# Reordering the prologue of an eight-core transformer block: modulation weights in one transfer, rotary query products first, absorbed products in two groups of heads

### What is the reference?

```python
mod = (silu(c) @ wmod).reshape(1, 6, 1, -1)            # sa, ca, ga, sb, cb, gb
h = layernorm(x) * (1 + ca) + sa
q = rmsnorm(h @ wq_a.T) @ wq_b.T                       # 16 heads, 128 "nope" + 64 rotary
ckv = h @ wkv_a.T                                      # 64 latent + 64 rotary
kv, k_pe = rmsnorm(ckv[..., :64]), rope(ckv[..., 64:])
q_abs = einsum('bhsd,hdc->bhsc', q_nope, w_k)          # absorbed queries, 64 per head
scores = (q_abs @ kv.T + rope(q_pe) @ k_pe.T) * SCALE  # causal
attn = softmax(scores) @ kv                            # per head, latent
x = x + ga * (einsum('bhsc,hdc->bhsd', attn, w_v).reshape(s, -1) @ wo.T)
h = layernorm(x) * (1 + cb) + sb
x = x + gb * experts(h)                                # 8 experts, the best 2 per row
```

### Which lines change?

The diff touches seven places:

- The modulation weights of the first norm come in one transfer, and both halves are spread one after the other. The bias product runs ahead of the projection of the queries.
- The rotary query weights are loaded, and their products run, ahead of both foldings.
- Key projections and turned tokens alternate two tiles at a time.
- The absorbed products are split into heads 0 to 7 and 8 to 15, around the second folding and with banks of their own.
- The turns of query heads 8 to 15 come after the first score product; the copies of them are placed later too.
- The weights `wmod_b` and `wo` are each loaded in two parts, with semaphores of their own.
- VectorE, ScalarE and GpSimd get the matching order.

```diff
 @block.sync
-            sp.dma_start(wmod_a[:, :, HID:], wmod_a_d[:, :, HID:]).then_inc(ld["mod_ca"], 16)
+            sp.dma_start(wmod_a[:], wmod_a_d).then_inc(ld["mod_a"], 16)
...
-            sp.dma_start(wmod_a[:, :, 0:HID], wmod_a_d[:, :, 0:HID]).then_inc(ld["mod_sa"], 16)
...
-            sp.dma_start(kab[:], kab_d).then_inc(ld["kab"], 16)
-            folding_weights(0)
             sp.dma_start(wqp1[:], wqp1_d).then_inc(ld["wqp"], 16)
...
             sp.dma_start(rope_s[:], rope_d).then_inc(ld["rope"], 16)
+            sp.dma_start(kab[:], kab_d).then_inc(ld["kab"], 16)
+            folding_weights(0)
             folding_weights(1)
...
-            sp.dma_start(wmod_b[:], wmod_b_d).then_inc(ld["mod_b"], 16)
+            sp.dma_start(wmod_b[:, :, 0:HID], wmod_b_d[:, :, 0:HID]).then_inc(ld["mod_ga"], 16)
...
-            sp.dma_start(wo[:], wo_d).then_inc(ld["wo"], 16)
+            for g in range(2):
+                sp.dma_start(wo[:, 8 * g:8 * g + 8], wo_d[:, 8 * g:8 * g + 8]).then_inc(ld[f"wo{g}"], 16)
+            sp.dma_start(wmod_b[:, :, HID:], wmod_b_d[:, :, HID:]).then_inc(ld["mod_b"], 16)

 @block.scalar
-            take_a1(0)
             key_squares(0)
-            act.wait_ge(ld["mask"], 16)
-            act.activation(mask_b[:], mask_s[:], ACT.Copy).then_inc(round_done, 1)
             key_squares(1)
-            take_a1(1)
...
+                for odd in range(2):
+                    act.activation(q_pairs[:, 4 * g:4 * g + 4, odd, ROPE:DH],
+                                   ps[:, ABS_BANKS[g][odd], 0:4 * KVL]..., ACT.Copy,
+                                   scale=rms[:, SQ:SQ + 1]).then_inc(qabs_done, 1)
...
+            take_a1(0)
+            take_keys()
             absorbed(0)
+            take_a1(1)
+            take_queries(0)
+            act.wait_ge(ld["mask"], 16)
+            act.activation(mask_b[:], mask_s[:], ACT.Copy).then_inc(round_done, 1)
+            own_part(0)
             absorbed(1)
-            take_keys()
             act.wait_ge(ga_mm, 1)
             act.activation(ga[:], ps[:, GA_BANK, 0:HID], ACT.Copy).then_inc(ga_done, 1)
-            take_queries(0)
-            own_part(0)
-            take_queries(2)
...
             own_part(1)
             take_scores(0)
+            take_queries(2)

 @block.vector
+            dve.wait_ge(mod_mm, 2)
+            dve.tensor_copy(sa_b[:], spread(SA_BANK)).then_inc(sab_done, 1)
...
             key_tokens(0)
-            take_a2(0)
+            key_tokens(1)
+            key_squares(0)
             rotary_keys(0)
-            key_squares(0)
-            dve.tensor_copy(csb[:], ...)
-            key_tokens(1)
+            key_squares(1)
             key_latents(0)
             rotary_products(0)
-            take_a2(1)
+            take_a2(0)
             rotary_products(1)
-            key_squares(1)
             rotary_keys(1)
             key_latents(1)
+            take_a2(1)
+            dve.tensor_copy(csb[:], ...)
...
-            take_queries(1)
             dve.tensor_scalar(k_t[:, BANK:2 * BANK], ps[:, 1, :], k_col, None, ALU.mult).then_inc(kt_dve, 1)
+            take_queries(1)
             choose_queries(0)
-            take_queries(3)
             max_last(0)
             max_first(0)
             max_rest(0)
+            take_queries(3)
             max_last(1)

 @block.tensor
-            keep_warm(11)
+            keep_warm(10)
...
             spread_columns(CA_BANK, HID).then_inc(mod_mm, 1)
-            keep_warm(2, FRONT_BANK)
+            spread_columns(SA_BANK, 0).then_inc(mod_mm, 1)
...
             mm.then_inc(mean_mm, 1)
-            pe.wait_ge(ld["mod_sa"], 16)
-            spread_columns(SA_BANK, 0).then_inc(mod_mm, 1)
+            (the bias product, which stood behind the projection of the queries)
...
             key_projections(0)
             turn_tokens(2)
+            key_projections(1)
             turn_tokens(3)
-            key_projections(1)
-            fold_queries(0)
-            products(wqp1, wqp2, ROT_BANKS)
-            pe.wait_ge(a1_done, 1)
-            pe.wait_ge(a2_done, 1)
-            fold_queries(1)
+            key_projections(2)
+            key_projections(3)
+            products(wqp1, wqp2, ROT_BANKS, 0, BANK)
+            fold_queries(0)
             turn_keys(0)
-            pe.wait_ge(a1_done, 2)
-            pe.wait_ge(a2_done, 2)
-            products(a_1, a_2, (A2_BANK, A2_BANK + 1))
-            first_gate()
-            turn_queries(0)
-            turn_queries(1)
-            turn_keys(1)
-            turn_queries(2)
-            turn_queries(3)
+            absorbed_products(0)
+            fold_queries(1)
+            pe.wait_ge(qabs_done, 2)
+            turn_keys(1)
+            pe.wait_ge(qrot_done, 4)
+            turn_queries(0)
+            pe.wait_ge(a1_done, 2)
+            turn_queries(1)
+            absorbed_products(1)
+            first_gate()
...
             scores_own(0)
+            pe.wait_ge(qabs_done, 4)
             scores_last(0)
             scores_first(0)
+            turn_queries(2)
+            turn_queries(3)
             pe.wait_ge(qt_act, 2)
             pe.wait_ge(qt_dve, 2)
             scores_last(1)
```

More of the change, by code:

```diff
@@ L169, in build @@
         ps = ctx.enter_context(nc.psum_tensor("ps", [P, 8, BANK], F32))
-        ld = {n: sem("ld_" + n) for n in ("small", "mod_ca", "mod_sa", "win", "ident", "mask", "rope", "kab", "wqp", "oab", "wo",
-                                          "mod_b", "wqn0", "wqn1", "xk_q", "xk0", "xk1")}
+        ld = {n: sem("ld_" + n) for n in ("small", "mod_a", "win", "ident", "mask", "rope", "kab", "wqp", "oab", "wo0", "wo1",
+                                          "mod_ga", "mod_b", "wqn0", "wqn1", "xk_q", "xk0", "xk1")}
         ld_exp = [sem(f"ld_exp{e}") for e in range(E)]
@@ L215, in build @@
         A1_BANK, A2_BANK = 3, 5
+        ABS_BANKS = ((6, 1), (5, 6))
         WARM_BANK, FRONT_BANK, REST_BANK = 6, 4, 3
@@ L345, in _ @@
             take_turned(3)
-            take_a1(0)
             key_squares(0)
-            act.wait_ge(ld["mask"], 16)
-            act.activation(mask_b[:], mask_s[:], ACT.Copy).then_inc(round_done, 1)
             key_squares(1)
-            take_a1(1)
             def absorbed(g):
-                act.wait_ge(qp_mm, 3 + g)
-                act.wait_ge(sq_done, NT + 1)
+                act.wait_ge(qp_mm, 4 + 2 * g)
                 act.wait_ge(rms_done, 1)
-                act.activation(q_pairs[:, :, g, ROPE:DH], ps[:, A2_BANK + g, :].rearrange("p (n c) -> p n c", c=KVL), ACT.Copy,
-                               scale=rms[:, SQ:SQ + 1]).then_inc(qabs_done, 1)
+                for odd in range(2):
+                    act.activation(q_pairs[:, 4 * g:4 * g + 4, odd, ROPE:DH],
+                                   ps[:, ABS_BANKS[g][odd], 0:4 * KVL].rearrange("p (n c) -> p n c", c=KVL), ACT.Copy,
+                                   scale=rms[:, SQ:SQ + 1]).then_inc(qabs_done, 1)
             def take_queries(j):
@@ L541, in _ @@
             dve.wait_ge(mean_mm, 1)
-            def centred(cols):
+            for cols in (slice(0, QL), slice(QL, CIN)):
                 for k in range(KH):
@@ L545, in centred @@
                                              ps[:, MEAN_BANK, cols], ALU.mult, ALU.subtract).then_inc(wc_done, 1)
[L547 to L550, removed]
             dve.wait_ge(ln_rstd, 1)
@@ L558, in _ @@
             statistics([0, 1, 2, 3], 1)
+            dve.wait_ge(ld["xk1"], 16)
+            statistics([4, 5, 6, 7], 5)
             dve.wait_ge(sq_done, 1)
             dve.tensor_scalar(ms[:, SQ:SQ + 1], ssq[:, SQ:SQ + 1], 1.0 / QL, RMS_EPS, ALU.mult, ALU.add).then_inc(ms_done, 1)
-            dve.wait_ge(ld["xk1"], 16)
-            statistics([4, 5, 6, 7], 5)
             def key_tokens(g):
@@ L601, in _ @@
             key_tokens(0)
-            take_a2(0)
+            key_tokens(1)
+            key_squares(0)
             dve.wait_ge(ld["rope"], 16)
             rotary_keys(0)
-            key_squares(0)
+            key_squares(1)
+            key_latents(0)
+            rotary_products(0)
+            take_a2(0)
+            rotary_products(1)
+            rotary_keys(1)
+            key_latents(1)
+            take_a2(1)
             dve.wait_ge(csil_done, 1)
             dve.tensor_copy(csb[:], csil[:].unsqueeze(2).to_broadcast([P, KH, P])).then_inc(csb_done, 1)
-            key_tokens(1)
-            key_latents(0)
-            rotary_products(0)
-            take_a2(1)
-            rotary_products(1)
-            key_squares(1)
-            rotary_keys(1)
-            key_latents(1)
             c, n = half(rope_c, 1), half(rope_n, 1)
@@ L803, in _ @@
             factor(slice(0, 4), 2)
+            factor(slice(4, 8), 3)
             pool.wait_ge(ms_done, 1)
@@ L825, in latent_factor @@
                 pool.tensor_tensor(rms[:, part], ms[:, part], half_neg[:, part], ALU.pow).then_inc(rms_done, 1)
-            factor(slice(4, 8), 3)
```

(57 more changed lines are left out.)

### What does the profiler show before the change?

How to read it: one execution, slowest core, us unless ns; L and a number is a source line. 1 busy time by engine, 2 the same in 40 slices (tenths; PEclk the granted TensorE clock), 3 DMA queues, 4 the chain that set the end, 5 groups by cost and what they waited for, 6 DMA issues and landing times.

```text
span 110.7 us, 2436 instructions; the slowest of 8 cores (108.5 to 110.7 us)
## 1 busy us (share of the span) xinstructions
PE 102.3 (92%) x882; PEld 84.4 (76%) x882; DVE 74.5 (67%) x218; ACT 66.2 (60%) x167; POOL 61.1 (55%) x54
## 2 busy tenths in 40 slices
PE   6839989999989999999999999999899999999990
PEld 6839868957447968787888899987698878688990
DVE  0104649459868799999979978787845498624471
ACT  4143055165179569698997979898699411236430
POOL 0001005708392079995392066849699797997420
PEclk9985999999999999999999999999999999999999
DMA  2799999999999999993000000000000000000001
GB/s 14 150 314 327 318 294 279 394 338 343 299 336 357 339 351 321 338 348 131 0 0 6 0 0 6 0 3 0 0 6 0 3 0 0 0 6 3 0 0 47
DMA packets 4172, 15.69 MB, mean 142 GB/s; under 512 B 576, under 2 KB 1600, under 8 KB 3904
## 3 DMA queue, kind: packets, MB, share of 16 engines
q1 hardware_dynamic: 3872, 15.44, 43.1%
q10 hardware_dynamic: 288, 0.10, 0.4%
HBM read 15.40 MB, written 0.13 MB: 140 GB/s over the span
## 4 chain that ended last, share of the span: by engine, by line
PE 75%; DVE 10%; DMA 6%; ACT 3%; issue 3%; DVEq 0%; ACTq 0%
PE ps L1088 7%; DMA wmod_a<-in_wmod_a 6%; PE ps L1159 5%; PE ps L1282 5%; PE ps L1260 5%; PE ps L1153 5%; PE ps L1106 4%; PE ps L1121 4%; PE ps L1045 4%; PE ps L1000 4%; PE ps L994 3%; PE ps L951 3%; PE ps L1131 3%; PE ps L1185 3%; PE ps L1003 2%
## 5 line engine op out<-in xcount | busy, mean ns | idle before, releaser
L878 POOL TENSOR_TENSOR lo_first<-w_first,w_hi 128x1536 fp32r<-128x1536 f32 x4 | 13.8, 3456 | 10.5 <-ACT w_hi L420 10.5
L800 POOL TENSOR_TENSOR rstd<-var_e,half_neg 128x4 f32<-128x4 f32 (+1 forms) x3 | 2.6, 869 | 17.1 <-DVE var_e L534 17.1
L399 ACT ACTIVATE probs<-ps,neg_use 128x128 f32<-128x128 f32 x32 | 9.1, 368 | 1.1 <-DVE neg_use L656 1.0
L490 ACT ACTIVATE act_hi<-ps 128x256 fp32r<-128x256 f32 x8 | 3.1, 384 | 9.1 <-PE ps L1269 9.1
L1153 PEld LDWEIGHTS ps<-v_either,probs_t 128*128 128x128 f32 x48 | 6.3, 190 | 2.2 <-issue 1.2
L928 PE MATMUL ps<-warm_mat 128*128 128x128 f32 x38 | 7.0, 348 | 1.0 <-DVE k_tok L507 1.0
L774 DVE TENSOR_TENSOR act_lo<-ps,act_hi 128x256 fp32r<-128x256 f32 x8 | 3.4, 425 | 6.2 <-ACT act_hi L490 5.9
L1159 PE MATMUL ps<-k_tok,probs_t 128*64 128x65 f32 x192 | 7.4, 226 | 0.0
L1153 PE MATMUL ps<-v_either,probs_t 128*128 128x130 f32 x48 | 6.9, 280 | 0.5 <-DVE q_all L671 0.4
L928 PEld LDWEIGHTS ps<-warm_mat 128*128 128x128 f32 x38 | 6.4, 259 | 1.0 <-DVE k_tok L507 1.0
L1159 PEld LDWEIGHTS ps<-k_tok,probs_t 128*64 128x64 f32 x192 | 6.2, 137 | 1.0
(11 more groups left out here) (222 smaller groups left out, 303.5 us busy)
## 6 DMA issues: line engine op xcount, KB each, us to landing
w_first<-in_w_exp SPq DMA_DIRECT2D x4, 768.0 KB, 26.0
wo<-in_wo SPq DMA_DIRECT2D x1, 2048.0 KB, 23.6
wqn<-in_wqn SPq DMA_DIRECT2D x2, 768.0 KB, 14.0
wqn<-in_w_exp SPq DMA_DIRECT2D x2, 768.0 KB, 24.5
x_tok<-in_xk SPq DMA_DIRECT2D x2, 512.0 KB, 7.9
wmod_b<-in_wmod_b SPq DMA_DIRECT2D x1, 1024.0 KB, 17.3
x_t<-in_w_exp SPq DMA_DIRECT2D x1, 768.0 KB, 25.2
x_tok<-in_w_exp SPq DMA_DIRECT2D x1, 768.0 KB, 27.4
```

The source lines that it names most:

```text
L399: act.activation(probs[:, p % 2, u * P:(u + 1) * P], sx(p % 2)[:, u * P:(u + 1) * P], ACT.Exp, bias=bias[:, u:u + 1]).then_inc(exp_x, 1)
L878: pool.tensor_tensor(w_parts[e][1][:, :, parts], w_exp[e][:, :, parts], w_parts[e][0][:, :, parts].bitcast(F32), ALU.subtract).then_inc(lo ...
```

### How fast was the old version?

| | before |
|---|---|
| time, median of 3 runs | 112.47 us (112.39 to 113.02) |
| the profiled execution: time, span of its slowest core | 112.49 us, 110.7 us (core 1) |
| spans of the eight cores | 108.5 to 110.7 us |
| mean granted TensorE clock | core 1: 0.985; core 3: 0.999; the others 1.0 |
| busy, share of the span | PE 92%, DVE 67%, ACT 60%, POOL 55% |
| the chain that ended last, by engine | PE 75%, DVE 10%, DMA 6%, ACT 3%, issue 3% |
| data read | 15.40 MB, first slices of 2.77 us: 14, 150, 314, 327 GB/s |

### What happened to the run time?

The kernel now needs 5.5% more time.

The changed kernel took 118.54 us (median of 4 runs, 118.18 to 118.98) against 112.43 us for the kernel before (112.08 to 113.02). The ratio is 1.0551, with a 95% interval of 1.0489 to 1.0614. The profiled execution took 118.52 us; its slowest core was core 0 with a span of 116.7 us, and the eight spans went from 109.2 to 116.7 us (before: 108.5 to 110.7).

What follows compares the result with a forecast made beforehand. TensorE was taken to set the pace before the attention loop and almost unbroken from there. Start 0.0, stops removed -1.5, stop added +2.3 gave +0.8 us, damped to +0.6: 113.1 us, range 111.6 to 114.6.

Steps and rivals of the forecast that it cites:

- The stop: Before the last scores, TensorE waits for VectorE's copy of heads 8 to 15 behind pair 0's maxima; about 2.3 us added.
- The clock: A long stop could also lower the granted clock, as on this core near the start; worse, but given no size.
- The start: First multiplication waits for 512 KB instead of 256, up to 0.8 us later; replaced dummy products and bias product offset it: 0.0.
- The stops that were taken away: Waits for turned tokens (0.60), folded weights (0.60) and absorbed queries (0.69), mostly covered by interleaved work: -1.5 us.
- The damping: Exponentials of pair 0 start earlier, lowering the sum a little, from +0.8 to +0.6 us.
- That nothing later can make up for a shift: From the attention loop on, almost unbroken TensorE work in order; a shift of its start should reach the end.
- The forecast's case for a faster kernel: Large transfer lands almost as early, front saves another 1 us, maxima run in 2.5 us: 111.3 us; faster by over 0.5%: 0.23.

### Why was the prediction wrong?

The forecast was 113.1 us, with a range of 111.6 to 114.6; measured were 118.5 us against 112.4. The direction was right, and so was the place of the stop; the size was a tenth of what came (+0.6 against +6.1 us), mainly because the sum had no term for the clock.

The main cause of the outcome is the place of one copy on VectorE. Heads 8 to 15 are turned behind the first score product, and VectorE copies its half of them only behind the maxima of the first pair of heads, while TensorE, which works in order, waits for it. TensorE stood still for 3.03 us, and on the slowest core the granted clock then fell to about half, so that the next 5.2 us of work took 8.4. With the copy put ahead of those maxima, and nothing else altered, the ratio to the kernel before fell from 1.055 to 1.010. With that late turning alone put into the kernel before, the ratio was 1.047.

Point by point:

- **The stop, forecast at 2.3 us.** It was there, where the forecast put it, and measured 3.03 us. The forecast first read 3.9 us from the first scores to the last ones off the trace of before and then shortened it to 3.4, in the hope that a slow small step among the maxima would shrink; it came out at 3.9 (from 37.24 to 41.15 us), as that step still took 1.19 us (0.17 us in the next pair of heads). Of the 3.9 us the turning of heads 8 to 15 filled 0.9, not 1.07. Freed of the clock effect, the 2.15 us by which the early copy shortens the stop were worth about 2.1% or 2.4 us: that is the distance between a kernel with the stop filled by dummy products (ratio 1.023) and one with the stop shortened to 0.88 us (ratio 1.002), both with the modulation weights in 1 KB rows.
- **The clock, left out of the sum.** This is the step that failed. The prediction named it in one clause ("a long stop could also lower the granted clock") and gave it no time. Seven of the eight cores fell to half speed behind the stop. On them the next stage took 6.8 to 8.4 us, against 5.2 on the one core that kept its clock. Twelve dummy products in the stop kept the clock behind it at 1.0 on all eight cores and saved 2.1% or 2.3 us (1.043 to 1.023, both kernels with the modulation weights in 1 KB rows; without the dummy products four of the eight cores had fallen there). The trace of the kernel before had shown the case: its slowest core stood idle for 2.1 us at the start, and its clock fell to half at 8 to 11 us. The Trainium skill ("TensorE: Matmul & The Clock Gate", section "What's actually happening") says that the array's clock is gated: half rate after idleness, full rate once the array has been busy. The traces agree: the sixteen instructions of the first value folding took 1.95 us where the clock had stayed up, and 3.68 us behind the stop.
- **The start, forecast as even.** It came 0.4 us later, on the slowest cores (7.72 against 7.31 us) as in the median. The forecast looked only at the bytes of the large transfer. `small`, the 30 KB that ScalarE needs before TensorE can begin, landed 4.2 to 7.0 us after its issue in place of 1.7 to 2.4, together with the 512 KB, whose rows were now of 4 KB. Since TensorE needs both, that delay itself cost little: an estimate of 0.4 us, from the 0.2 us by which `small` landed behind the weights and the 0.2 us of ScalarE's step on it. With the weights in two transfers of 1 KB rows `small` was early again and the ratio fell from 1.055 to 1.043, about 1.3 us, but TensorE started no earlier (7.3 us in the median against 6.2). Where that 1.3 us comes from stays open. The Trainium skill ("DMA: Bandwidth & Descriptors", section "Queues, rings and completion order") says that each DMA engine takes turns between its queues packet by packet. That fits `small` and the weights, both of 128 rows, landing 0.2 us apart on every core, and the count of packets, which rose from 4316 to 4716 when the 128 rows of the weights became 512; no run here showed the turns themselves.
- **The stops that were taken away, forecast at -1.5 us.** From the first product to the first own scores the slowest cores differ by 1.5 us, but that is not the forecast's 1.5: 1.07 us of it is the turning of heads 8 to 15, which only moved, so only 0.4 us is saved. The slowest core had also lost 2.7 us at the start, where its first products took about twice as long as on a core that did not wait, and the slowest core of before just over 1 us. In the medians of eight cores, 27.7 us against 24.7, the saving without the turning is 1.9 us, a little more than forecast.
- **The damping, forecast at -0.2 us.** It did not happen. The exponentials of the first pair wait for a copy of the last scores, and those scores were what the stop held up: they began at 44.5 us, 0.5 us behind the start of that copy. Counted from the first own scores, that is 10.5 us in place of 6.6.
- **That nothing later can make up for a shift.** This held. From the first turned probabilities to the end both kernels took 67.2 to 67.6 us on every core.
- **The forecast's case for a faster kernel, 111.3 us.** It took another 1 us off the front and let the maxima run in 2.5 us. If these 2.5 us are the maxima alone, the sum leaves out the copy of 0.68 us and should have given about 112. None of it came: the step from the first scores to the last took 3.9 us.

In shares of the time of before, each a difference of two ratios and good to about 1 point: the loading of the modulation weights 1.2%, the lower clock 2.1%, the stop 2.1%. What is left of the change is 0.2%, which is within its interval of -0.3 to +0.7. With the copy put ahead of the maxima and the weights in 1 KB rows, the stretch from the first product to the first own scores is 3.2 us shorter than before, in the median. That is spent on a start that waits for twice the bytes (1.0 us), on work that was moved and not saved (1.07 us) and on the rest of the stop (0.88 us). Whether another order keeps more of it was not tried.

### What carries over to other kernels?

A new wait of TensorE of about 3 us in the middle of dense work should be priced twice: once for its length, and once more for the half clock of the work behind it, which here was about as dear as the stop. When a copy is moved behind other work on its engine, ask which in-order engine has it next on its list; the cure was to move one line. When a transfer at the very start is enlarged, look at which small transfers on other queues run beside it and who waits for them, not only at its own bytes. And when an edit that was made for one reason gives the expected time, look in the trace whether that reason moved: here the small transfer became early, the time fell, and the start did not move with it.

### What did the runs show of the hardware that was not expected?

- The same stop of 3.03 us lowered the clock on seven cores of eight and left one alone, and the loss was of two sizes: about 1.6 us (five cores, at 6.8 us for the next stage in place of 5.2) and 3.1 us (two cores, at 8.3 and 8.4 us). In the kernel before with the late turns the eight cores again split into 6.8 to 6.9 and 8.1 to 8.2 us. In the kernel with the 1 KB rows four cores kept their clock (5.2 us), two took 6.8 and two 8.1 and 8.2 us. What decides between them was not tested.
- Dummy products into an unused bank held the clock up as well as real ones: 1.00 in the stage behind, at a busy time of 2.82 us in 3.18.
- On the slowest core of the changed kernel the granted clock reads 1.00 at 8 to 13 us, where the sixteen instructions of the first products took 3.78 us in place of 2.02. On another core, whose next products were just as slow, it reads 0.54 to 0.60. Whether the record misses a stretch or something else slowed them was not settled.
- The landing of 30 KB on another queue went from 1.7 to 2.4 us up to 4.2 to 7.0 us when the large transfer beside it had rows of 4 KB in place of 1 KB; with two transfers of 1 KB rows and the same 512 KB it was back at 1.7 to 2.6 us.
